# Reordering side sums on VectorE in an RK4 scan whose stages pass through TensorE

**Profiler page.** One profiled execution on the slowest core, in us unless ns is written; L12 is line 12 of the kernel. 1 busy time (PEld: TensorE's weight loads), 2 busy tenths in 40 slices (PEclk: granted clock), 3 DMA queues, 4 the chain that ended last, 5 costly groups with the idle time before them and its releaser, 6 DMA issues.

```text
span 5585.0 us, 848594 instructions
## 1 busy us (share of the span) xinstructions
PE 4553.0 (82%) x394763; PEld 4139.7 (74%) x394763; DVE 5229.5 (94%) x33104; ACT 2682.4 (48%) x12552; POOL 5.7 (0%) x16
## 2 busy tenths in 40 slices
PE   7887888888888888888888888888888888888887
PEld 3447777777777777777777777777777777777777
DVE  5568999999999999999999999999999999999999
ACT  3334444444444444444444444444444444444444
POOL 0000000000000000000000000000000000000000
PEclk9999999999999999999999999999999999999999
DMA  5100000000000000000000000000000000000000
GB/s 224 48 16 1 0 8 0 8 0 0 8 0 8 0 8 0 7 0 0 8 0 8 0 8 0 0 8 0 8 0 8 0 0 8 0 8 0 8 0 8
DMA packets 11599, 57.09 MB, mean 10 GB/s; under 512 B 2616, under 2 KB 2616, under 8 KB 8512
## 3 DMA queue, kind: packets, MB, share of 16 engines
q1 hardware_dynamic: 11056, 55.84, 2.5%
q10 hardware_dynamic: 528, 1.05, 0.1%
HBM read 40.11 MB, written 16.78 MB: 10 GB/s over the span
## 4 chain that ended last, share of the span: by engine, by line
PE 53%; DVE 35%; issue 7%; ACT 3%; DMA 1%; DVEq 0%; SPq 0%; ACTq 0%
PE ps L642 48%; DVE xb L683 17%; DVE tanh_parts L683 7%; DVE xb L843 5%; ACT xb L452 3%; DVE xb L862 3%; PE ps L531 2%; DVE drive L683 1%; DVE xb L955 1%; PE ps L586 1%; PE ps L549 1%; PE ps L565 1%; PE ps L575 1%; DMA xb<-in_x 0%; DVEq L1074 0%
## 5 line engine op out<-in xcount | busy, mean ns | idle before, releaser
L642 PE MATMUL ps<-coup,tanh_parts 128*16 128x96 f16 (+1 forms) x393408 | 4206.4, 202 | 955.2 <-DVE tanh_parts L683 942.7
L642 PEld LDWEIGHTS ps<-coup,tanh_parts 128*16 128x16 f16 x393408 | 3979.2, 90 | 1183.1 <-DVE tanh_parts L683 1169.1
L683 DVE SCALAR_TENSOR_TENSOR xb<-xb 128x64 f32<-128x64 f32 (+2 forms) x17412 | 2949.0, 211 | 17.7
L452 ACT ACTIVATE xb<-xb 128x24 f32<-128x24 f32 (+1 forms) x4098 | 941.5, 230 | 2385.0 <-DVE xb L683 2341.8
L843 DVE STREAM_TRANSPOSE xb<-ps 128x96 f32<-128x96 f32 (+1 forms) x6144 | 1620.6, 270 | 106.6 <-PE ps L642 8.8
L683 DVE SCALAR_TENSOR_TENSOR tanh_parts<-xb,tanh_parts 128x24 f16<-128x24 f32 (+1 forms) x4098 | 709.1, 173 | 16.5
L501 ACT ACTIVATE xb<-xb 128x64 f32<-128x64 f32 x2048 | 500.5, 244 | 64.1
L458 ACT ACTIVATE tanh_parts<-xb 128x24 f16<-128x24 f32 (+1 forms) x2050 | 470.6, 230 | 64.6
L862 DVE SCALAR_TENSOR_TENSOR xb<-xb 128x64 f32<-128x64 f32 x2049 | 456.5, 223 | 37.8 <-issue 1.1
L470 ACT ACTIVATE tanh_parts<-xb 128x24 f16<-128x24 f32 (+1 forms) x2048 | 356.7, 221 | 121.0
L464 ACT ACTIVATE xb<-xb 128x64 f32<-128x64 f32 x1024 | 262.2, 256 | 0.8
(11 more groups left out here) (69 smaller groups left out, 712.8 us busy)
## 6 DMA issues: line engine op xcount, KB each, us to landing
xb<-in_x SPq DMA_DIRECT2D x8, 2048.0 KB, 7.8
drive<-in_x_pt SPq DMA_DIRECT2D x8, 2048.0 KB, 25.0
out_pt<-drive SPq DMA_DIRECT2D x16, 1024.0 KB, 5.4
drive<-in_coupling_t SPq DMA_DIRECT2D x8, 512.0 KB, 12.0
mask_v<-in_cond SPq DMA_DIRECT2D x8, 132.0 KB
probs<-in_wo ACTq DMA_DIRECT2D x1, 1024.0 KB, 5.6
w_qkv<-in_wq SPq DMA_DIRECT2D x1, 64.0 KB, 3.8
w_qkv<-in_wk SPq DMA_DIRECT2D x1, 64.0 KB, 5.3
```

What stands on the lines that cost most here:

```text
L452: nc.scalar.activation(cols(tanh_sb, CHUNKS[j]), cols(q, CHUNKS[j]), ACT.Tanh, scale=unit_of[1.0])\
L642: last = nc.tensor.matmul(product(s, o)[SQ * g:SQ * g + ROWS, :], tanh_parts[:, s % 2, k, :], coup[:, k, part, g, n0:n1, :].rearrange("p c ...
L683: return V.scalar_tensor_tensor(out=out, in0=a, scalar=factor, in1=c, op0=ALU.mult, op1=op1)
```

**Old kernel.**

- time, median of the runs: 5586.82 us
- the profiled execution: time, span: 5586.82 us, 5585.0 us
- PE busy, of the span: 4553.0 us, 82%
- DVE busy: 5229.5 us, 94%
- ACT busy: 2682.4 us, 48%
- chain that ended last: PE 53%, DVE 35%, issue 7%, ACT 3%
- PE idle ahead of the matmuls of the scan (L642): 955.2 us, 942.7 of them until DVE's `tanh_parts`
- DVE transposes (L843), x6144: 1620.6 us busy, 270 ns each

**Reference program.**

```python
def derivative(q, p, drive):
    dq = q - q ** 3 / 3.0 - p + drive + tanh(q) @ coupling.T + bias
    dp = EPSILON * (q + ALPHA - BETA * p)
    return dq, dp

def rk4_step(q, p, drive):                    # q, p: 8 x 1024
    dq1, dp1 = derivative(q, p, drive)
    dq2, dp2 = derivative(q + 0.5 * DT * dq1, p + 0.5 * DT * dp1, drive)
    dq3, dp3 = derivative(q + 0.5 * DT * dq2, p + 0.5 * DT * dp2, drive)
    dq4, dp4 = derivative(q + DT * dq3, p + DT * dp3, drive)
    q_next = clip(q + DT / 6.0 * (dq1 + 2 * dq2 + 2 * dq3 + dq4))
    p_next = clip(p + DT / 6.0 * (dp1 + 2 * dp2 + 2 * dp3 + dp4))
    return q_next, p_next
```

**Modification.**

`q_sum_g0` leaves the stretch ahead of `rest_of` in stage 0 and runs in the last stage of the step ahead, where `drive_step_of` stood; `drive_step_of` runs in stage 0 behind `rest_of`. `g0_of` goes ahead of `z_of_first` in the last stage. `forecast_third` and `with_first_part(1, ...)` go from the end of `until_rest` to the start of `after_rest`, in the same order of the program, but behind the loop's end rather than ahead of it. `p_sum_g0` goes ahead of `cubic_of(1, ...)`. The number of operations in a step is unchanged.

```diff
-            def g0_of():
-
+            def g0_of(now):
+
+                dve.wait_ge(side_ready, now)
                 axpy(g0[:, :], p_st[:, :], -BETA, q_st[0][:, :])
...
             axpy(g0[:, :], p_st[:, :], -BETA, q_st[0][:, :]).then_inc(setup, 1)
             dve.wait_ge(setup, 11)
-            drive_step_of(0)
+            q_sum_g0()
...
                 q_of(s, 1, now)
                 if s == 0:
                     y_less_g0()
-                    q_sum_g0()
                     z_of_second()
...
                 rest_of(parity, 1, made)
+                return made
+
+            def after_rest(s, now_at, made):
+
                 if s == 0:
-
                     forecast_third(made)
                     with_first_part(1, z_first_part, z2, made)
-                return made
-
-            def after_rest(s, now_at, made):
-
-                if s == 0:
+                    p_sum_g0()
                     cubic_of(1, made)
-                    p_sum_g0()
+                    drive_step_of(now_at)
                     base_of(1, made)
...
                 if s == 3:
-                    dve.wait_ge(side_ready, made - 1)
+                    g0_of(made - 1)
                     z_of_first()
-                    g0_of()
                     with_first_part(0, z_first_part, z, made)
                     cubic_of(0, made)
-                    drive_step_of(1 - now_at)
+                    q_sum_g0()
                     base_of(0, made)
```

**Effect.** Run time went up by 1.3%.

The kernel after took 5655.09 us (median; 5651.72 to 5657.28), the kernel before 5585.28 us beside it. The ratio is 1.0126, 95% interval 1.0106 to 1.0145: slower by 70 us. One of the four runs of before took 9180.61 us, a disturbed run that the ratio leaves out; without it the median of before is 5583.74 us.

What follows compares the result with a forecast made beforehand. It took a ring of TensorE matmuls and waits for the last transpose and tanh as the bound, VectorE counting only where its sums delay the next first transpose. 5586.8 + 35 + 15 = 5637 us; predicted 5635, range 5592 to 5680.

Steps and rivals of the forecast that it cites:

- 35 us for the drive step: Stage 0, behind the rest of tanh: one added operation, wholly on the chain at the loop's end, 256 x 0.135 us.
- 15 us for g0 ahead of z: Last stage of a step: a gap delays what follows about 0.13 us, about 0.10 of it slack; 512 x 0.03 us.
- the strongest way to be faster: Loop's jump, directly behind the rest of tanh, is hidden there while the sums run on as before; about 5580 us.
- I count nothing for it: Stage 0, one operation fewer ahead of the rest of tanh: VectorE then waits there for ScalarE's tanh instead; 0 us.
- the 0.03 us: Last stage of a step: what remains of the about 0.13 us delay after about 0.10 us of slack, 512 times.

**Why the prediction was right about the direction, and which steps missed.**

The forecast was 5635 us in a range of 5592 to 5680; measured were 5655 us. The direction is right, and the time lies in the range, but that is luck: the sum had the wrong terms. It added 35 us for the drive step, which another part of the change gives back, and 15 us for g0 ahead of z, which costs nothing; it put nothing down for the new place of the loop's jump, which makes 68 us of the 70.

**Main cause: the loop's jump now has nothing to hide behind.** The change moves the forecast and the first-part sum of stage 0 from ahead of VectorE's loop end to behind it. From the branch to the next operation of VectorE 0.41 us pass, before and after. An operation issued ahead of the branch runs in that time for nothing; one behind it waits. After the change VectorE is idle for 0.30 us there in every pass. With both sums put back ahead of the jump, and all else of the change kept, the kernel took 5587.3 us, as before the change; with one of them back, 5621.7 us; with none, 5655.1 us. That is 33 to 34 us for each operation of 0.135 us, in 255 passes (0.135 x 255 = 34). The stage with the loop's end had no slack (its first transpose was already on the chain), so each arrives whole.

**The step that failed: the jump's place was worth nothing in the sum.** The prediction gave the jump's new place no term and named it only as the strongest way to be faster, to 5580 us, with the jump hidden behind the rest of tanh. It is the opposite. The rest of tanh waits for ScalarE, and the branch comes 0.09 us after it begins, so it hides next to nothing. The timeline of VectorE before already showed it, in the forecast and the first-part sum (one row, x2) and the cubic behind the jump:

```profile
3011.39 0.35 DVE L683 SCALAR_TENSOR_TENSOR xb<-xb 128x64 f32<-128x64 f32 x2
3011.89 0.23 DVE L862 SCALAR_TENSOR_TENSOR xb<-xb 128x64 f32<-128x64 f32 x1
```

The cubic began 0.50 us after the forecast, where two operations take 0.27 us; that gap of 0.23 us was what two hidden operations had left of the jump, not the jump's whole price.

**The drive step, forecast at 35 us: right by itself, zero in this company.** With the drive step alone moved, the kernel before took 5619.8 us, 34 us more. In the change it costs nothing, since the removal of the sum over g0 from its place ahead of z pays for it (next point).

**The removed operation, "I count nothing for it": missed.** It was read as work ahead of a wait for tanh, where a gap takes its place. But it also stood ahead of z, and the first-part sum ahead of the branch waits for z. With z one operation earlier the branch comes 0.07 to 0.09 us after the rest of tanh instead of 0.20. Exchanging just these two operations, z and the sum over g0, in the kernel with the drive step moved shows it: 5619.8 us became 5587.9. In the change as it is, that first-part sum stands behind the jump, so it can no longer hold the branch back; the branch is early there as well (0.09 us).

**g0 ahead of z, forecast at 15 us: nothing.** The new gap is there and TensorE's start does come 0.02 us later, but the next stage takes 0.02 us less (2.50 against 2.52), because TensorE's first matmul on chunk 1 no longer waits for that chunk's rest of tanh (it starts 0.689 us into the stage instead of 0.707); alone, the exchange of g0 and z took 5586.0 us against 5586.1. The prediction had the 0.03 us nearly right and left out that the next stage gives it back.

**Where it falls.** The prediction put the drive step's cost wholly on the stage with the loop's end, where VectorE's sums already made the first transpose late. The place was right: that stage takes 2.78 us against 2.53, the other seven stages of a pass 17.57 us against 17.56.

So the balance is: drive step +34 us, z earlier -32, g0 ahead of z 0, jump's place +68 (5655.1 - 5587.3); together 70, as measured. The new places of the p sum and of the sum over g0 were not tried alone. With both sums back ahead of the jump these two are still in the kernel, and it is within 1 us of the one with only the drive step and z moved (5587.3 against 5587.9), so together they weigh next to nothing. How the cost is split depends on the order in which the parts are moved. On the kernel before, the jump's place alone costs 36 us (5621.9 us). There the branch also comes 0.14 us earlier (0.07 us after the rest of tanh instead of 0.20), since no sum that waits for z is left ahead of it, and that gives back half of the 0.27 us of the two sums.

**What to carry to other kernels.**

In a hardware loop on an engine that is on the critical path, look up in the chain of waits what the engine has queued when its sequencer reaches the branch. Put the loop's end behind operations that are ready to run (here two of 0.135 us each were hidden whole; more were not tried), and not directly behind an operation that waits for another engine. In this kernel an operation's own wait ahead of the branch delayed the branch too, so what it waits for should be made early. Price a move across a loop's end by the operations that it takes out of the gap, not by a fixed cost of the jump.

**What the runs showed of the hardware.**

- VectorE's branch has a record of 56 ns, but 0.32 us pass until the sequencer's next instruction and 0.41 us until the next operation of the engine, in all eight kernels. The engine goes on meanwhile with what was issued. That fits the Trainium skill (Advanced Engine Details and Errata, Sequencer Loop), by which an instruction for the engine is pushed into a queue while control instructions are handled by the sequencer itself: here two sums of 0.22 us ran through the jump. Whether the 0.32 us are a fetch of instructions or the branch's own cost stays open.
- I had not expected a wait ahead of a branch to hold the branch back. Where the first-part sum stood ahead of the branch and z, for which it waits, was the fourth and last operation ahead of the rest of tanh, the branch came 0.12 us after z had ended, 0.20 us after the rest of tanh began (three kernels). In the other five it came 0.07 to 0.09 us after the rest of tanh began. So the wait held the sequencer, and not only the engine.
